# The end of layer 0: two closing norms taken by word, with the words on the partitions

## The chip, the cores and the metric

One core of a Trainium2 chip runs the whole program in one launch. The metric is the device time of the program in microseconds (us), lower is better. The engines of the core are TensorE (PE, with its weight loads as PEld), VectorE (DVE), ScalarE (ACT), GpSimd (POOL) and SyncE (SP), which here issues the DMAs. All data is float32 in the part that is changed.

## The reference

A two-layer language tower works on 2048 tokens with 128 features; each token is one of 64 words. Layer 0 sees a token only through its word and through the stretch of 256 tokens (of eight) in which it stands, because its attention treats each of eight stretches by itself. So after layer 0 there are only 8 x 64 = 512 different rows, and the kernel computes layer 0 for these 512 "words" and spreads the result to the 2048 tokens at the end. What matters here:

```
h = tok(x)                                  # row of the table for each token
h = h + attn0(layernorm(h))
h = h + moe0(layernorm(h))                  # in the kernel: hl, 512 columns
a = layernorm(h)            # eps 1e-5: (x - mean) / sqrt(var + eps)
...
h = h + attn1(a, ln_w, ln_b, ...)           # begins with
    xn = (a - mean(a)) * rsqrt(var(a) + 1e-6) * ln_w + ln_b
```

Layer 1 needs both h (it is added to later) and xn, each as 128 features on the partitions by 2048 tokens in the free dimension.

The mean of a is zero, and its variance is var / (var + 1e-5). The product of the two norms' factors is therefore 1 / sqrt(var * (1 + 1e-6) + 1e-5 * 1e-6), with a single root.

## The kernel before, in words

The program (`tower`) is a sequence of blocks. Each helper opens a scope, allocates its tiles and semaphores, and writes one program per engine; between blocks all engines meet at a barrier. Inside a block the order is fixed by the order in which each engine's instructions are written, and by explicit waits on semaphores. A scope's semaphores are cleared by GpSimd at the head of a later block (`clear_ended`).

In layer 0 the features lie on the partitions and the 512 words in the free dimension: hl is 128 x 512. The experts add their result to hl (L760). Then come three blocks:

- `norm_columns` "ln_d" from hl to ao and `norm_columns` "ln_e" from ao to xl. Each: a matmul with a matrix of 1/128 gives the mean of each column on all partitions (L210); VectorE subtracts it (L225); ScalarE squares (L217); a second matmul gives the variance (L212); ScalarE takes the root (L220); VectorE takes the reciprocal over 128 x 512 (L227) and multiplies (L230). With gamma and beta, L232 and L236 are used instead of L230. GpSimd writes the epsilon column (L206), after it has cleared the semaphores of the block before.
- `to_tokens` ("tok"). GpSimd clears in the onehot matrix (the word of each token, 128 x 2048) those entries that belong to the other stretch (L507), as two stretches of 64 words share 128 partitions. TensorE transposes hl and xl by 128 x 128 tiles (L513), VectorE and ScalarE copy the results to SBUF (L527, L535). Then for each of four chunks of 512 tokens TensorE multiplies the transposed words with the onehot chunk, once for h and once for xn (L521), and VectorE copies the chunk of h (L530) and ScalarE that of xn (L538) out of PSUM. h and xn have one PSUM bank each, so each chunk's matmuls wait for both copies of the chunk before.

After that `longhorn_inputs` begins layer 1: SyncE fetches the first weights (L1884), and TensorE multiplies xn with them (L1919). GpSimd clears semaphores and two small columns there (L1903). Layer 1 goes on with a scan (282 to 870 us of the span), a chain of 256 steps, and a product-key layer.

Of the kernel before, what the change touches and what calls it, by code (L numbers as in the profile page):

```python
# [9 lines left out]
ACT = mybir.ActivationFunctionType  # L10
ALU = mybir.AluOpType
AX_X = mybir.AxisListType.X

T = 2048
D = 128
VOCAB = 64
CH = 512
NCH = T // CH
# [34 lines left out]
def clear_ended(engine):  # L53

    for scope in Scope.ended:
        for sem in scope.sems:
            engine.sem_clear(sem)
        Scope.emptied.append(scope)
    Scope.ended = []
# [125 lines left out]
U = VOCAB  # L185
NP = CH
# [89 lines left out]
def attention_weights(s):  # L276

    return {n: s.sb(f"att_{n}", shape) for n, shape in dict(
        wq=[D, HEADS * D], wk=[D, HEADS * D], bq=[D, HEADS], bk=[D, HEADS], wv=[D, D], bv=[D, D], wo=[DH, HEADS, D],
        bo=[D, 1], masks=[D, 4], chooser=[MAXROWS, HEADS * NP]).items()}  # L280
# [5 lines left out]
def fetch_attention(sp, dram, k, loaded):  # L286
    for dst, src in ((k["wk"][:], "att_wk"), (k["wq"][:], "att_wq"), (k["bk"][:], "att_bk"), (k["bq"][:], "att_bq"),
                     (k["masks"][:], "att_masks"), (k["wv"][:], "att_wv"), (k["chooser"][SPLIT:], "att_chooser"),
                     (k["wo"][:].rearrange("p a b -> p (a b)"), "att_wo"), (k["bo"][:], "att_bo")):
        sp.dma_start(dst, dram[src]).then_inc(loaded, 16)  # L290
    sp.dma_start(k["bv"][:], dram["att_bv"].partition_broadcast(D)).then_inc(loaded, 16)
# [198 lines left out]
                                       op1=ALU.add).then_inc(S["out_stored"], 1)  # L490


def to_tokens(nc, ident, onehot, pairs):

    with Scope(nc, "tok") as s:
        turned = [s.sb(f"turned{x}", [D, NP]) for x in range(2)]
        turn_ps = s.ps("turn", [D, 2, CH])
        tok_ps = s.ps("tok", [D, 2, CH])
        cleared, turn_ready, turn_stored, tok_ready, stored = (
            s.sem(n) for n in ("cleared", "turn_ready", "turn_stored", "tok_ready", "stored"))  # L500
        by_head = lambda ap: ap.rearrange("p (c x t) -> p c x t", x=2, t=HT)
        with nc.Block() as block:
            @block.gpsimd
            def _(pool):
                clear_ended(pool)
                for x in range(2):
                    pool.memset(by_head(onehot[U * x:U * x + U, :])[:, :, 1 - x, :], 0.0).then_inc(cleared, 1)  # L507

            @block.tensor
            def _(pe):  # L510
                for x, (src, dst) in enumerate(pairs):
                    for q in range(NP // D):
                        mm = nc.tensor.transpose(turn_ps[:, x, q * D:(q + 1) * D], src[:, q * D:(q + 1) * D], ident[:])  # L513
                    mm.then_inc(turn_ready, 1)
                pe.wait_ge(cleared, 2)
                pe.wait_ge(turn_stored, 2)
                for c in range(NCH):
                    for x in range(2):
                        if c:
                            pe.wait_ge(stored, 2 * c)  # L520
                        nc.tensor.matmul(tok_ps[:, x, :], turned[x][:, c * D:(c + 1) * D], onehot[:, c * CH:(c + 1) * CH],  # L521
                                         start=True, stop=True).then_inc(tok_ready, 1)

            @block.vector
            def _(dve):
                dve.wait_ge(turn_ready, 1)
                nc.vector.tensor_copy(turned[0][:], turn_ps[:, 0, :]).then_inc(turn_stored, 1)  # L527
                for c in range(NCH):
                    dve.wait_ge(tok_ready, 2 * c + 1)
                    nc.vector.tensor_copy(pairs[0][1][:, c * CH:(c + 1) * CH], tok_ps[:, 0, :]).then_inc(stored, 1)  # L530

            @block.scalar
            def _(act):
                act.wait_ge(turn_ready, 2)
                nc.scalar.activation(turned[1][:], turn_ps[:, 1, :], ACT.Copy).then_inc(turn_stored, 1)  # L535
                for c in range(NCH):
                    act.wait_ge(tok_ready, 2 * c + 2)
                    nc.scalar.activation(pairs[1][1][:, c * CH:(c + 1) * CH], tok_ps[:, 1, :], ACT.Copy).then_inc(stored, 1)  # L538


def lay_out_attention(inp):
# [128 lines left out]
def fetch_expert(sp, dram, w, w_loaded, n):  # L670
    sp.dma_start(w[n % WB][:].rearrange("p b d -> p (b d)"), dram["moe_w"][n * D:(n + 1) * D, :]).then_inc(w_loaded[n % WB], 16)
# [1764 lines left out]
def tower(nc, dram, out):  # L2436

    with Scope(nc, "top") as s:
        h, xn = s.sb("h", [D, T]), s.sb("xn", [D, T])
        ones_over_d, ident = s.sb("ones_over_d", [D, D]), s.sb("ident", [D, D])  # L2440
        norms = s.sb("norms", [D, 6])
        norms_loaded = s.sem("norms_loaded")
        with Scope(nc, "l0") as a:
            onehot = a.sb("onehot", [D, T])
            words, xw = a.sb("words", [D, 2 * U]), a.sb("xw", [D, 2 * U])
            ao, hl, xl = (a.sb(n, [D, NP]) for n in ("ao", "hl", "xl"))
            comb_a, comb_b = a.sb("comb_a", [D, NP], BF16), a.sb("comb_b", [D, NP], BF16)
            att, att_loaded = attention_weights(a), a.sem("att_loaded")
            w_gate, row_masks, rt_loaded = a.sb("rt_w_gate", [D, EXPERTS]), a.sb("rt_masks", [D, 2]), a.sem("rt_loaded")
            moe_w = [a.sb(f"moe_w{b}", [D, 3, D]) for b in range(WB)]  # L2450
            moe_ident = a.sb("moe_ident", [D, EXPERTS])
            moe_loaded, moe_ident_loaded = [a.sem(f"moe_w{b}_loaded") for b in range(WB)], a.sem("moe_ident_loaded")

            def fetch_after_attention(sp):
                for n, name in enumerate(("att_gamma", "att_beta", "ln1_w", "ln1_b", "post_w", "post_b")):
                    sp.dma_start(norms[:, n:n + 1], dram[name]).then_inc(norms_loaded, 16)
                for dst, src in ((w_gate, "rt_gate"), (row_masks, "rt_masks")):
                    sp.dma_start(dst[:], dram[src]).then_inc(rt_loaded, 16)
                sp.dma_start(moe_ident[:], dram["moe_ident"]).then_inc(moe_ident_loaded, 16)
                for n in range(WB):  # L2460
                    fetch_expert(sp, dram, moe_w, moe_loaded, n)
                sp.wait_ge(norms_loaded, 16 * 6)

            embed(nc, dram["ids"], dram["table_t"], words, onehot,
                  first=((ones_over_d[:], dram["ones_over_d"]), (ident[:], dram["ident"])),
                  beside=lambda sp: fetch_attention(sp, dram, att, att_loaded))
            norm_columns(nc, "ln_a", words[:], xw[:], 2 * U, ones_over_d, 1e-5)
            attention0(nc, att, att_loaded, ident, xw, onehot, ao, beside=fetch_after_attention)
            norm_columns(nc, "ln_b", ao[:], hl[:], NP, ones_over_d, 1e-5, gamma=norms[:, 0:1], beta=norms[:, 1:2],
                         add_to=words[:, 0:U].unsqueeze(1).broadcast_to([D, HEADS, U]))  # L2470
            norm_columns(nc, "ln_c", hl[:], xl[:], NP, ones_over_d, 1e-5)
            router(nc, w_gate, row_masks, rt_loaded, ident, xl, comb_a, comb_b)
            experts(nc, dram, moe_w, moe_loaded, moe_ident, moe_ident_loaded, xl, hl, comb_a, comb_b)
            norm_columns(nc, "ln_d", hl[:], ao[:], NP, ones_over_d, 1e-5)
            norm_columns(nc, "ln_e", ao[:], xl[:], NP, ones_over_d, 1e-6, gamma=norms[:, 2:3], beta=norms[:, 3:4])
            to_tokens(nc, ident, onehot, ((hl, h), (xl, xn)))


        with Scope(nc, "l1a") as a:
# [23 lines left out]
            with Scope(nc, "l1t") as b:  # L2503
# [6 lines left out]
                turned = nc.dram_tensor("turned_scratch", [2, T, D], F32, kind="Internal").ap()  # L2510
# [23 lines left out]
            with Scope(nc, "l1f") as b:  # L2534
                xn = b.sb("xn", [D, T])
# [22 lines left out]
```

## Time and profile before

| | |
|---|---|
| median of 3 runs | 1726.69 us (1726.57 to 1728.9) |
| the profiled execution, its own time | 1729.31 us |
| its span | 1727.5 us |
| busy, share of the span | PE 70%, PEld 42%, DVE 79%, ACT 39%, POOL 51% |
| granted TensorE clock, mean over the span | 0.695 |

The span is divided into 40 slices in the page, and each digit is the busy share in tenths; the changed part lies in the sixth and seventh digit (216 to 302 us):

```profile
PE   4649967767878778778877777777777774634442
...
DVE  5743444669899898994588888888888885799996
ACT  3312115664654746441433333333333333122331
POOL 1000001059899898994246666666666661045544
PEclk9859978968988989888855555555555556756665
```

The clock row gives the TensorE clock that was granted, in tenths of 2.4 GHz; 5 is 1.2 GHz. Times in views are microseconds from the start of the span.

### The profile page before, as it was taken

To read this page: it belongs to the slowest core of one execution; us is meant where nothing else is said; L and a number is where in the kernel's file an instruction comes from. 1 tells how busy PE (TensorE), PEld (TensorE's weight loads), DVE (VectorE), ACT (ScalarE), POOL (GpSimd) and SP (SyncE) were. 2 spreads that over 40 slices of the span, in tenths; PEclk is the share of its full clock that TensorE was granted. 3 is DMA by queue.
4 is the path that set the end of the run, shared out by engine and by line. 5 is a ranking of instruction groups with operands and counts; after the bars stand their busy time and mean duration, and the time that the engine had idled before them with its cause. 6 is when DMAs were issued, how large, how long until landed. Compare 5 with 4: busy or idle time off the path is not lost. (4 is left out here: it accounts for less than half of the span.)

```text
span 1727.5 us, 30501 instructions
## 1 busy us (share of the span) xinstructions
PE 1214.1 (70%) x6899; PEld 723.6 (42%) x6904; DVE 1361.5 (79%) x6966; ACT 680.0 (39%) x1750; POOL 885.4 (51%) x1523
## 2 busy tenths in 40 slices
PE   4649967767878778778877777777777774634442
PEld 2114423213323233233566766766767762212221
DVE  5743444669899898994588888888888885799996
ACT  3312115664654746441433333333333333122331
POOL 1000001059899898994246666666666661045544
PEclk9859978968988989888855555555555556756665
DMA  2001201200000000003600000000000000000000
GB/s 84 1 0 55 64 18 27 59 9 1 0 1 0 1 0 1 0 1 81 98 1 6 0 6 2 4 6 0 6 6 0 6 0 8 1 4 5 6 7 7
DMA packets 73733, 25.12 MB, mean 15 GB/s; under 512 B 55764, under 2 KB 71110, under 8 KB 73462
## 3 DMA queue, kind: packets, MB, share of 16 engines
q1 hardware_dynamic: 73670, 24.48, 6.3%
q14 instruction: 47, 0.39, 0.1%
q8 instruction: 16, 0.26, 0.1%
HBM read 20.27 MB, written 4.19 MB: 14 GB/s over the span
## 5 line engine op out<-in xcount | busy, mean ns | idle before, releaser
L2328 DVE TENSOR_TENSOR_SCAN ls_st<-ls_a,ls_carry,ls_b_ps 128x512 f32<-128x512 f32 x192 | 234.8, 1266 | 25.3 <-ACT ls_a L2241 25.3
L2141 POOL TENSOR_TENSOR ls_qs<-ls_st,ls_qq 128x1024 f32<-128x1024 f32 x96 | 225.4, 2357 | 33.1 <-DVE ls_st L2328 18.0
L2180 PE MATMUL ls_y_ps<-ls_qs,top_ident 128*128 128x512 f32 x384 | 187.7, 638 | 5.0 <-POOL ls_qs L2141 4.8
L1612 ACT ACTIVATE tc_wb<-tc_state_ps 128x34 f32<-128x34 f32 x257 | 51.5, 200 | 323.6 <-PE tc_state_ps L1600 322.9
L2128 POOL TENSOR_TENSOR ls_a<-ls_sig,ls_nk 128x1024 f32<-128x1024 f32 x72 | 169.3, 2351 | 9.3 <-ACT ls_nk L2226 9.3
L1600 PE MATMUL tc_state_ps<-l1t_grad,l1t_up 128*64 128x17 f32 x1024 | 164.2, 268 | 0.0
L2241 ACT ACTIVATE ls_a<-ls_a 128x1024 f32<-128x1024 f32 x96 | 100.9, 1055 | 157.2 <-POOL ls_a L2128 116.1
L1600 PEld LDWEIGHTS tc_state_ps<-l1t_grad,l1t_up 128*64 128x64 f32 x1024 | 153.7, 227 | 0.0
L1588 PE MATMUL tc_p_ps<-tc_wb,l1t_ab 128*64 128x17 f32 x512 | 93.3, 263 | 74.9 <-DVE tc_wb L1688 72.3
L1454 POOL COPY l1t_raw<-l1t_kT 128x32 f32 (+1 forms) x66 | 13.9, 211 | 228.6 <-PE tc_state_ps L1600 228.6
L2180 PEld LDWEIGHTS ls_y_ps<-ls_qs,top_ident 128*128 128x128 f32 x384 | 82.2, 215 | 113.2 <-issue 104.5
L1581 PE MATMUL tc_p_ps<-tc_wb,l1t_kq 128*64 128x17 f32 x1024 | 107.3, 277 | 30.4 <-ACT tc_wb L1612 30.4
L2319 DVE TENSOR_TENSOR ls_b_ps<-ls_dx_ps,ls_kk 128x512 f32<-128x512 f32 x192 | 122.7, 687 | 0.0
L1566 PE MATMUL tc_gram_ps<-l1t_raw,l1t_kq 128*64 128x16 f32 x518 | 101.6, 277 | 17.9 <-POOL l1t_kq L1456 17.9
L1588 PEld LDWEIGHTS tc_p_ps<-tc_wb,l1t_ab 128*64 128x64 f32 x512 | 73.3, 203 | 95.0 <-issue 87.4
L1634 ACT ACTIVATE tc_tiny<-tc_sums,tc_tiny 64x1 f32<-64x1 f32 x256 | 99.2, 387 | 14.8
L931 PE MATMUL pk_wt_ps<-top_ident,pk_pair 128*50 128x128 f32 x64 | 17.5, 428 | 121.2 <-POOL pk_pair L896 121.2
L1594 PE MATMUL tc_p_ps<-tc_wb,l1t_ab 128*64 128x17 f32 x512 | 101.7, 279 | 0.0
L1581 PEld LDWEIGHTS tc_p_ps<-tc_wb,l1t_kq 128*64 128x64 f32 x1024 | 79.7, 207 | 51.0 <-ACT tc_wb L1612 51.0
L1473 POOL TENSOR_TENSOR l1t_up<-l1t_rows,l1a_head_rows 64x128 f32<-64x128 f32 x264 | 97.3, 395 | 0.1
L2168 PE MATMUL ls_red_ps<-ls_yg,l1s_w_red 128*128 128x512 f32 x48 | 41.5, 960 | 77.8 <-DVE ls_yg L2337 77.8
L1591 PE MATMUL tc_p_ps<-l1t_z_part,l1t_ab 128*64 128x17 f32 x512 | 95.9, 268 | 0.0
(448 smaller groups left out, 3651.4 us busy)
## 6 DMA issues: line engine op xcount, KB each, us to landing
l_moe_w<-in_moe_w SPq DMA_DIRECT2D x34, 192.0 KB, 2.3
turned_scratch<-tp_token SPq DMA_DIRECT2D x8, 256.0 KB, 3.9
l1t_rows<-turned_scratch SPq DMA_DIRECT2D x8, 256.0 KB, 5.3
emb_ids_i<-in_ids SPq DMA_DIRECT2D x1, 1024.0 KB, 4.8
l1t_raw<-in_cos SPq DMA_DIRECT2D x4, 256.0 KB, 3.4
l1t_tokens<-in_sin SPq DMA_DIRECT2D x4, 256.0 KB, 3.9
hidden_scratch<-l1t_zbar SPq DMA_DIRECT2D x8, 128.0 KB, 3.2
l1t_tokens<-hidden_scratch SPq DMA_DIRECT2D x8, 128.0 KB, 2.1
```

Of the source, the lines that this page charges most:

```text
L1566: nc.tensor.matmul(gram_ps[j // 2][:, j % 2, :], lhs, raw[b][:, j].rearrange("p a b -> p (a b)"), start=(j % 2 == 0), stop=(j % 2 == 1), s ...
L1581: nc.tensor.matmul(p_ps[pb][rows_, 0:EXT], kq[b][:, j, half, :], wb[j % 2][:, 0, :], start=True, stop=False, skip_group_check=True)
L1588: nc.tensor.matmul(p_ps[pb][0:RW, 0:EXT], ab[b][:, j, 0:RW], wb[j % 2][:, 1, :], start=False, stop=False, skip_group_check=True)
L1594: nc.tensor.matmul(p_ps[pb][RW:D, 0:EXT], ab[b][:, j, RW:D], wb[j % 2][:, 1, :], start=False, stop=False, skip_group_check=True)
L1600: mm = nc.tensor.matmul(state_ps[half * RW:half * RW + RW, 0:EXT], up[b][:, j, heads].rearrange("p a b -> p (a b)"), grad[j % 2][:], start ...
L1634: nc.scalar.activation(tiny[:, 4:5], sums[:, 0:1], ACT.Identity, scale=tiny[:, 1:2], bias=sums[:, 2:3]).then_inc(S["factor_done"], 1)
L2128: nc.gpsimd.tensor_tensor(a_[p][:], wide(sig[k % 2][:]), nk2[:, 2 * p:2 * p + 2, :], ALU.mult).then_inc(S["pool_a_ready"], 1)
L2141: nc.gpsimd.tensor_tensor(qs[n % QS][:], st[n % ST][:], qq[:, 2 * p:2 * p + 2, :], ALU.mult).then_inc(S["qs_ready"], 1)
L2180: mm = nc.tensor.matmul(y_ps[:], ident[:], qs[n % QS][:, j, :], start=False, stop=(p == PAIRS_N - 1 and j == 1))
L2241: nc.scalar.activation(a_[n % PAIRS_N][:], a_[n % PAIRS_N][:], ACT.Copy, bias=1.0).then_inc(S["a1_ready"], 1)
L2319: V.tensor_tensor(b_ps[:, j, :], dx_ps[:], kk[:, 2 * p + j, :], ALU.mult).then_inc(S["b_ready"], 1)
L2328: V.tensor_tensor_scan(st[n % ST][:, j, :], a_[p][:, j, :], b_ps[:, j, :], carry[:, k % NT, 2 * p + j:2 * p + j + 1], ALU.mult, ALU.add).t ...
```

## The change

The two norm blocks and the old `to_tokens` become one block. hl is transposed first, so that the words lie on the partitions (128 words x 4 tiles of 128 features). ScalarE copies the transposed tiles to SBUF in two halves of two tiles. The norms are then taken by word, along the free dimension: VectorE sums (`reduce_sum`), scales the sum by -1/128 and adds this negative mean; ScalarE squares with the negative mean as bias and with an accumulator output (`accum_out`), which gives the sum of squares as one column per tile, and takes the root of two columns at once, with scale (1 + 1e-6)/128 and bias 1e-5 * 1e-6; VectorE takes the reciprocal of two columns and multiplies. TensorE spreads the plain words to h in four matmuls (banks 0 to 3) and then the scaled words to xn in four (banks 4, 5, 0, 1), where the last two wait for the copies of h out of banks 0 and 1. gamma and beta are applied by ScalarE when it evacuates xn, where the features lie on the partitions again. At the head of the block ScalarE takes a root of one column, whose result is not used. GpSimd writes epsilon, then clears the onehot's entries, and clears old semaphores last. The block has 15 semaphores, the old `to_tokens` had 5 and each norm 9.

```
--- before.py
+++ after.py
@@ -490,52 +490,103 @@
                                        op1=ALU.add).then_inc(S["out_stored"], 1)
 
 
-def to_tokens(nc, ident, onehot, pairs):
-
+def to_tokens(nc, ident, onehot, src, scale, shift, h, xn):
+
+    EPS_1, EPS_2 = 1e-5, 1e-6
     with Scope(nc, "tok") as s:
-        turned = [s.sb(f"turned{x}", [D, NP]) for x in range(2)]
-        turn_ps = s.ps("turn", [D, 2, CH])
-        tok_ps = s.ps("tok", [D, 2, CH])
-        cleared, turn_ready, turn_stored, tok_ready, stored = (
-            s.sem(n) for n in ("cleared", "turn_ready", "turn_stored", "tok_ready", "stored"))
+        words, centred, scaled, squares = (s.sb(x, [D, NP]) for x in ("words", "centred", "scaled", "squares"))
+        total, nmean, var, rstd = (s.sb(x, [D, NCH]) for x in ("total", "nmean", "var", "rstd"))
+        eps = s.sb("eps", [D, 1])
+        turn_ps, tok_ps = s.ps("turn", [D, 2, CH]), s.ps("tok", [D, 6, CH])
+        S = {n: s.sem(n) for n in ("cleared eps_set turn_ready words_ready total_ready nmean_ready centred_ready var_ready "
+                                   "std_ready rstd_ready scaled_ready h_ready x_ready h_stored x_stored").split()}
         by_head = lambda ap: ap.rearrange("p (c x t) -> p c x t", x=2, t=HT)
+        half = lambda ap, k: ap[:, 2 * k * D:(2 * k + 2) * D]
+        pair = lambda ap, k: ap[:, 2 * k:2 * k + 2]
+        wide = lambda ap, k: pair(ap, k).unsqueeze(2).broadcast_to([D, 2, D])
+        by_tile = lambda ap: ap.rearrange("p (t d) -> p t d", d=D)
+        cols = lambda c: slice(c * CH, (c + 1) * CH)
+        bank = lambda x, c: tok_ps[:, c if x == 0 else (4 + c) % 6, :]
         with nc.Block() as block:
             @block.gpsimd
             def _(pool):
+                pool.memset(eps[:], EPS_1 * EPS_2).then_inc(S["eps_set"], 1)
+                pool.wait_ge(S["eps_set"], 1)
+                for x in range(2):
+                    pool.memset(by_head(onehot[U * x:U * x + U, :])[:, :, 1 - x, :], 0.0).then_inc(S["cleared"], 1)
                 clear_ended(pool)
-                for x in range(2):
-                    pool.memset(by_head(onehot[U * x:U * x + U, :])[:, :, 1 - x, :], 0.0).then_inc(cleared, 1)
 
             @block.tensor
             def _(pe):
-                for x, (src, dst) in enumerate(pairs):
-                    for q in range(NP // D):
-                        mm = nc.tensor.transpose(turn_ps[:, x, q * D:(q + 1) * D], src[:, q * D:(q + 1) * D], ident[:])
-                    mm.then_inc(turn_ready, 1)
-                pe.wait_ge(cleared, 2)
-                pe.wait_ge(turn_stored, 2)
+                for k in range(2):
+                    for t in range(2):
+                        mm = nc.tensor.transpose(turn_ps[:, k, t * D:(t + 1) * D], src[:, (2 * k + t) * D:(2 * k + t + 1) * D],
+                                                 ident[:])
+                    mm.then_inc(S["turn_ready"], 1)
+                pe.wait_ge(S["cleared"], 2)
                 for c in range(NCH):
-                    for x in range(2):
-                        if c:
-                            pe.wait_ge(stored, 2 * c)
-                        nc.tensor.matmul(tok_ps[:, x, :], turned[x][:, c * D:(c + 1) * D], onehot[:, c * CH:(c + 1) * CH],
-                                         start=True, stop=True).then_inc(tok_ready, 1)
+                    pe.wait_ge(S["words_ready"], c // 2 + 1)
+                    nc.tensor.matmul(bank(0, c), words[:, c * D:(c + 1) * D], onehot[:, cols(c)], start=True,
+                                     stop=True).then_inc(S["h_ready"], 1)
+                for c in range(NCH):
+                    pe.wait_ge(S["scaled_ready"], c // 2 + 1)
+                    if c >= 2:
+                        pe.wait_ge(S["h_stored"], c - 1)
+                    nc.tensor.matmul(bank(1, c), scaled[:, c * D:(c + 1) * D], onehot[:, cols(c)], start=True,
+                                     stop=True).then_inc(S["x_ready"], 1)
+
+            @block.scalar
+            def _(act):
+                act.wait_ge(S["eps_set"], 1)
+                nc.scalar.activation(rstd[:, 0:1], eps[:], ACT.Sqrt)
+                for k in range(2):
+                    act.wait_ge(S["turn_ready"], k + 1)
+                    nc.scalar.activation(half(words, k), turn_ps[:, k, 0:2 * D], ACT.Copy).then_inc(S["words_ready"], 1)
+                for k in range(2):
+                    act.wait_ge(S["nmean_ready"], k + 1)
+                    for t in range(2 * k, 2 * k + 2):
+                        x = nc.scalar.activation(squares[:, t * D:(t + 1) * D], words[:, t * D:(t + 1) * D], ACT.Square,
+                                                 bias=nmean[:, t:t + 1], accum_out=var[:, t:t + 1])
+                    x.then_inc(S["var_ready"], 1)
+                    act.wait_ge(S["var_ready"], k + 1)
+                    nc.scalar.activation(pair(rstd, k), pair(var, k), ACT.Sqrt, scale=(1.0 + EPS_2) / D,
+                                         bias=eps[:]).then_inc(S["std_ready"], 1)
+                for c in range(NCH):
+                    act.wait_ge(S["x_ready"], c + 1)
+                    nc.scalar.activation(xn[:, cols(c)], bank(1, c), ACT.Identity, scale=scale,
+                                         bias=shift).then_inc(S["x_stored"], 1)
 
             @block.vector
             def _(dve):
-                dve.wait_ge(turn_ready, 1)
-                nc.vector.tensor_copy(turned[0][:], turn_ps[:, 0, :]).then_inc(turn_stored, 1)
+                V = nc.vector
+
+                def centre(k):
+                    dve.wait_ge(S["words_ready"], k + 1)
+                    V.reduce_sum(pair(total, k), by_tile(half(words, k)), AX_X).then_inc(S["total_ready"], 1)
+                    dve.wait_ge(S["total_ready"], k + 1)
+                    V.tensor_scalar(pair(nmean, k), pair(total, k), -1.0 / D, None, ALU.mult).then_inc(S["nmean_ready"], 1)
+                    dve.wait_ge(S["nmean_ready"], k + 1)
+                    V.tensor_tensor(by_tile(half(centred, k)), by_tile(half(words, k)), wide(nmean, k),
+                                    ALU.add).then_inc(S["centred_ready"], 1)
+
+                def scale_rows(k):
+                    dve.wait_ge(S["std_ready"], k + 1)
+                    V.reciprocal(pair(rstd, k), pair(rstd, k)).then_inc(S["rstd_ready"], 1)
+                    dve.wait_ge(S["rstd_ready"], k + 1)
+                    V.tensor_tensor(by_tile(half(scaled, k)), by_tile(half(centred, k)), wide(rstd, k),
+                                    ALU.mult).then_inc(S["scaled_ready"], 1)
+
+                def keep(c):
+                    dve.wait_ge(S["h_ready"], c + 1)
+                    V.tensor_copy(h[:, cols(c)], bank(0, c)).then_inc(S["h_stored"], 1)
+
+                centre(0)
+                centre(1)
+                dve.wait_ge(S["centred_ready"], 2)
+                scale_rows(0)
+                scale_rows(1)
                 for c in range(NCH):
-                    dve.wait_ge(tok_ready, 2 * c + 1)
-                    nc.vector.tensor_copy(pairs[0][1][:, c * CH:(c + 1) * CH], tok_ps[:, 0, :]).then_inc(stored, 1)
-
-            @block.scalar
-            def _(act):
-                act.wait_ge(turn_ready, 2)
-                nc.scalar.activation(turned[1][:], turn_ps[:, 1, :], ACT.Copy).then_inc(turn_stored, 1)
-                for c in range(NCH):
-                    act.wait_ge(tok_ready, 2 * c + 2)
-                    nc.scalar.activation(pairs[1][1][:, c * CH:(c + 1) * CH], tok_ps[:, 1, :], ACT.Copy).then_inc(stored, 1)
+                    keep(c)
 
 
 def lay_out_attention(inp):
@@ -2471,9 +2522,7 @@
             norm_columns(nc, "ln_c", hl[:], xl[:], NP, ones_over_d, 1e-5)
             router(nc, w_gate, row_masks, rt_loaded, ident, xl, comb_a, comb_b)
             experts(nc, dram, moe_w, moe_loaded, moe_ident, moe_ident_loaded, xl, hl, comb_a, comb_b)
-            norm_columns(nc, "ln_d", hl[:], ao[:], NP, ones_over_d, 1e-5)
-            norm_columns(nc, "ln_e", ao[:], xl[:], NP, ones_over_d, 1e-6, gamma=norms[:, 2:3], beta=norms[:, 3:4])
-            to_tokens(nc, ident, onehot, ((hl, h), (xl, xn)))
+            to_tokens(nc, ident, onehot, hl, norms[:, 2:3], norms[:, 3:4], h, xn)
 
 
         with Scope(nc, "l1a") as a:
```

## Rows read from the trace of the kernel before

**Rows 1.** Timeline, 234 to 277 us: start, duration, engine, line, operation, idle before.

```profile
234.98 0.69 DVE L760 TENSOR_TENSOR l_hl<-l_hl,moe_out_ps 128x512 f32<-128x512 f32 x1 [1.22 <-PE moe_out_ps L723]
...
235.99 1.10 PE L210 MATMUL ln_d_mean_ps<-l_hl,top_ones_over_d 128*128 128x512 f32 x2 [1.05 <-PEq L686]
236.59 0.10 POOL L206 MEMSET ln_d_eps<- 128x1 f32 x1 [101.87 <-SPq L202]
237.12 0.69 DVE L225 TENSOR_TENSOR ln_d_centred<-l_hl,ln_d_mean_ps 128x512 f32<-128x512 f32 x1 [1.46 <-PE ln_d_mean_ps L210]
237.84 0.63 ACT L217 ACTIVATE ln_d_squared<-ln_d_centred 128x512 f32<-128x512 f32 x1 [5.81 <-DVE ln_d_centred L225]
...
240.68 1.28 ACT L220 ACT_TABLE_LOAD   x1 [2.21 <-PE ln_d_var_ps L212]
241.97 0.69 ACT L220 ACTIVATE ln_d_std<-ln_d_var_ps,ln_d_eps 128x512 f32<-128x512 f32 x1
242.69 3.35 DVE L227 RECIPROCAL ln_d_rstd<-ln_d_std 128x512 f32<-128x512 f32 x1 [4.88 <-ACT ln_d_std L220]
...
258.45 1.08 PE L513 MATMUL tok_turn_ps<-top_ident,l_hl 128*128 128x128 f32 x4 [5.80 <-PEq L202]
259.05 1.95 POOL L507 MEMSET l_onehot<- 64x1024 f32 x2 [11.26 <-SPq L502]
...
261.17 3.75 PE L521 MATMUL tok_tok_ps<-l_onehot,tok_turned 128*128 128x512 f32 x4 [0.78 <-ACT tok_turned L535]
262.16 0.34 PEld L521 LDWEIGHTS tok_tok_ps<-l_onehot,tok_turned 128*128 128x128 f32 x1 [0.52 <-issue]
263.01 0.34 PEld L521 LDWEIGHTS tok_tok_ps<-l_onehot,tok_turned 128*128 128x128 f32 x1 [0.52 <-issue]
...
266.14 0.19 PEld L521 LDWEIGHTS tok_tok_ps<-l_onehot,tok_turned 128*128 128x128 f32 x1 [0.24 <-issue]
266.57 0.19 PEld L521 LDWEIGHTS tok_tok_ps<-l_onehot,tok_turned 128*128 128x128 f32 x1 [0.24 <-issue]
...
272.97 0.60 ACT L538 ACTIVATE top_xn<-tok_tok_ps 128x512 f32<-128x512 f32 x1 [2.07 <-PE tok_tok_ps L521]
273.83 0.33 SPq L1884 DMA_DIRECT2D li_w_in<-in_lh_in  x1
...
276.00 5.25 PE L1919 MATMUL li_xl_ps<-top_xn,li_w_in 128*128 128x512 f32 x8 [3.06 <-DMA li_w_in<-in_lh_in]
```

**Rows 2.** Busy time by stretch (PE, PEld, DVE, ACT, POOL), granted TensorE clock, DMA share, GB/s.

```profile
237.00:240.00 3.00, 1.56 (x3) 0.50 (x2) 0.69 (x1) 0.63 (x1) 0.00 (x0) 0.70 0.00 0
261.00:264.00 3.00, 2.83 (x4) 1.18 (x4) 0.69 (x1) 0.02 (x1) 0.00 (x0) 0.50 0.02 5
264.00:267.00 3.00, 2.31 (x5) 0.68 (x4) 0.23 (x1) 0.60 (x1) 0.00 (x0) 0.75 0.00 0
278.00:280.00 2.00, 2.00 (x5) 0.92 (x4) 0.00 (x0) 1.03 (x2) 0.00 (x0) 0.71 0.68 183
282.00:870.00 588.00, 450.09 (x1026) 189.40 (x1026) 484.21 (x618) 314.71 (x509) 416.49 (x224) 0.85 0.10 19
```

**Rows 3.** Groups by form, whole span: shapes, count, busy us, mean ns, idle before.

```profile
L1294 ACT ACTIVATE gn_sc<-gn_sc,tp_nmx 128x138 f32<-128x138 f32 x16 | 6.3, 400 | 1.8 <-DVE tp_nmx L1358 1.8
...
L971 ACT ACTIVATE pk_tokens<-pk_out_ps 128x128 f32<-128x128 f32 x16 | 4.4, 278 | 18.9 <-PE pk_out_ps L941 18.9
...
L1739 ACT ACTIVATE tf_scaled<-tf_turn_ps,l1t_b_col,l1t_g_col 128x512 f32<-128x512 f32 x4 | 3.1, 773 | 2.7 <-PE tf_turn_ps L1795 2.7
L1294 ACT ACTIVATION_READ_ACCUMULATOR gn_sc<-gn_sc,tp_nmx 128x1 f32 x16 | 3.0, 190 | 0.0
...
L1621 ACT ACTIVATE tc_tiny<-l1t_grad 64x1 f32<-64x1 f32 x1 | 0.2, 203 | 0.0
...
L648 DVE TENSOR_REDUCE rt_total<-rt_left 128x4 f32<-128x256 f32 x1 | 0.4, 420 | 0.0
...
L650 DVE RECIPROCAL rt_total<-rt_total 128x4 f32<-128x4 f32 x1 | 0.2, 178 | 0.0
```

## The prediction

> **What bounds the kernel now.** I read the page's slices first, only to place the change: it lies between 234 and 274 us of the span, where no engine is above seven tenths busy (the sixth and seventh slice). Then I read this stretch in order of time [rows 1], the granted clock in it [rows 2], and last the durations that nearby operations have elsewhere [rows 3].
>
> In the timeline the reader is to see one chain with nothing beside it. The experts' last addition into hl runs 234.98 to 235.67 on VectorE. Every next instruction waits for the one before on another engine: mean matmul 235.99, centring 237.12, squares 237.84, a table load 240.68, root 241.97, a reciprocal of 3.35 us at 242.69, and the same again for the second norm [rows 1]. The tokens' part begins with the transposes at 258.45, its last copy (ScalarE, 272.97) ends at 273.57, and the next stage's first DMA is issued at 273.83 [rows 1]. So from 235.67 to 273.57, 37.9 us, all is on the path: what the new block takes less than 37.9 us is the gain. The next stage starts with a weight fetch issued by SyncE after the block, and TensorE gets it at 276.00 [rows 1]; nothing of that fetch is under way before the block ends, so the whole stage simply moves, and with it all behind it.
>
> **What goes.** Two norm blocks (ln_d, ln_e), each with mean, centring, square, variance, root and reciprocal over 128x512, and the block boundaries (the last write 235.67 to the first matmul 235.99 shows about 0.3 us for one [rows 1]). The two transposed copies, and the four rounds in which TensorE waits for both evacuations of the round before, because both outputs had only one bank each. I don't sum these parts: since the chain is serial, the stage's 37.9 us are their sum. I build the new block's own time from 235.67.
>
> **The new chain, step by step.**
>
> 1. Block entry 0.3 us: engines start at 235.97. TensorE transposes hl at once; four transposes took 1.08 us at 258.45 [rows 1], so two take 0.65 us at most. Cost on the path nothing, since step 2 hides it until 237.8; without that cover it would be 0.65.
>
> 2. ScalarE can't copy the words yet: it first waits for the epsilon column, then loads the root's table and takes one root. The memset of epsilon now stands ahead of the semaphore clearing. Before, with nine clears ahead, it ran at 236.59, and TensorE entered at 235.99 [rows 1]; so it starts between 236.0 and 236.6, and I take 236.1 as the clears are behind it now. It lasts 0.10, and a handoff costs between 0.03 (VectorE to ScalarE, 237.12 + 0.69 = 237.81 to 237.84) and 0.17 (GpSimd to TensorE, 261.00 to 261.17) [rows 1]; I take 0.1. Load 236.3 to 237.58 (1.28, and the root behind it starts 0.01 after its end [rows 1]). The root of a column 0.20 [rows 3]. ScalarE is free at 237.8.
>
> 3. Copy of the first half of the words, PSUM 128x256: between 0.28 (128x128) and 0.60 (128x512, row 272.97) [rows 1, 3]; by length 0.38. First half 238.16, second 238.5. Queued behind the load on ScalarE are these copies, the squares and all xn evacuations; TensorE and VectorE both wait for the first of them.
>
> 4. TensorE also needs the onehot cleared: GpSimd starts at about 236.25 (it waits for its own epsilon memset), two memsets 1.95 us [rows 1], and the handoff: 238.3. That is the later one by 0.1. The first h spread starts at 238.3. The clearing of semaphores that came first now follows these memsets, beside the spreads.
>
> 5. Eight spreads of 128x512, two passes each, are now the chain. A pass takes 0.85 at half clock (weight loads 262.16 and 263.01) and 0.43 at full (266.14 and 266.57) [rows 1]. TensorE is at full clock until 237.4 to 238.2 in the old trace: 237 to 240 has a mean grant of 0.70, in the two levels 1.2 us at 2.4 GHz and 1.8 us at 1.2 GHz [rows 2]. There it had run 1.1 us of matmuls just before; in the new block it runs only two transposes, so I expect 1.2 GHz at 238.3. The rise: after 276.00 the weights stream without a gap, and 278 to 280 has 0.71 [rows 1, 2], that is a rise near 279.2, with four passes done at half. In the tokens' part four passes at half ran from 261.17 (0.50 for 261 to 264), and 264 to 267 has 0.75, a rise near 265.5 [rows 1, 2]. So I take four passes at half, 3.4 us, and twelve at full, 5.16 us: issue ends at 246.86, and the last pass lands a little later: at half the four passes from 261.17 took 3.75 against 4 x 0.85 = 3.40, a tail of 0.35 [rows 1], at full I take half of it, 0.17. The spreads are done at 247.03. Bounds: all sixteen full 6.9 us, all half 13.6 us.
>
> 6. Last evacuation of xn with scale and bias columns, 128x512 from PSUM: 0.77 [rows 3], not the 0.60 of the old copy [rows 1]. With a handoff of 0.03 the block ends at 247.83. The three evacuations before it fit in the 0.86 us per spread, and h leaves through VectorE at 0.69.
>
> **What is hidden under the spreads.** The norm by word must deliver its first half when the fifth spread could start, 238.3 + 3.4 + 1.7 = 243.4. VectorE: sum of 128x256 0.42, a small scaling 0.18 as the reciprocal of 128x4 (the nearest small row), centring 0.43 by length from the sum's row [rows 3], with three handoffs of 0.03: 1.1 per half from 238.2, so the negative means stand at 238.9 and 240.0 and both centrings are done at 240.4. ScalarE: a square of 128 elements with bias and accumulator is 0.40 plus a read of 0.19 [rows 3], at most 1.2 per pair, and a root of two columns between 0.20 (one column [rows 3]) and 0.69 (512 columns [rows 1]), taken as 0.3, near the short one: 240.4 for the first half and 242.0 for the second. VectorE again: reciprocal 0.18, scaling 0.43, three handoffs: first half 241.1, second 242.6. Slack 2.3 us for the first, 2.5 for the second (needed at 245.1). The old reciprocal over 512 columns, 3.35 us, has become one over two columns, since the words lie on the partitions. Bank reuse: spread seven needs bank 0 free; VectorE copies h after the scaling, so 243.3 and 244.0, wanted at 245.1 and 246.0. The slack here is 1.8, the smallest. If this cover is gone, each late microsecond beyond it goes to the end one for one.
>
> 7. Behind the block: fifteen semaphores instead of five are cleared on GpSimd by the next stage. Nine clears delayed its memset by 0.6 (236.59 against 235.99 [rows 1]), so ten more cost about 0.7; nothing there is wanted before TensorE starts, 2.2 us after the DMA issue (273.83 to 276.00 [rows 1]). No cost; without that cover 0.7.
>
> **Sum.** The old end is 273.57, the new 247.83: 25.7 us less. The profiled execution took 1729.31 in all, so it would take 1703.6; the median shown is 2.6 lower, and I carry the difference over: 1726.69 - 25.7 = 1701.0.
>
> One rule speaks against step 2. The trace shows the load 1.28 us long with the root directly behind it [rows 1]. The Trainium skill, "ScalarE: Activation LUTs", section "What ACT_TABLE_LOAD costs", gives a switch of tables 1.28 us of load and about 1.38 us of drain, 2.66 us in all. By that, an estimate from the page, the copies would come 1.4 us later and the sum 1702.4. Here the load follows an idle ScalarE before and after the change, and in the trace no drain stands behind it.
>
> **Rivals.** (a) The clock never falls: for it, 237 to 238.2 still at full [rows 2], against it the small work before 238.3. The spreads take 6.9 us, the end is 246.15, the time 1699.3. (b) The clock stays at half throughout the block: for it, the two half-clock stretches from 258.45 to 264.92, 6.5 us with one gap [rows 1]; against it, the new spreads have no gaps. 13.6 us of spreads, end 238.3 + 13.6 + 0.35 + 0.81 = 253.06, the time 1706.2. (c) ScalarE or the norm chain is late: the first copy by up to 1.4 us (memset behind other work, slow handoffs), or the norm by more than its slack of 1.8 to 2.5. The time 1702.4. (d) The change doesn't do what it says, the path's gain being given back: something that the next stage waits for comes at a fixed time. Against: its weights are requested only after the block [rows 1]. The time stays at 1726.7. (e) Slower: the earlier, lighter passage leaves TensorE at a lower clock in the long scan, 282 to 870, where it is busy 450 of 588 us at a mean grant of 0.85 [rows 2]. That work is 450 x 0.85 = 383 us at full. TensorE would become the bound once the mean grant is under 383 / 588 = 0.65, and the 25.7 us are eaten at 383 / 614 = 0.62. At 0.60 the scan would take 638 us, 50 more, and the kernel 1751. Against it: each restart in the timeline climbs back within a few microseconds.
>
> **How the numbers follow.** Forecast 0.71, with its own range 1699.8 to 1703 (the spread of the rise by two passes either way, 0.8 us, and of steps 2 to 4 by 0.6, and the 0.1 to 2.2 us by which runs of one kernel lie apart); (a) 0.10, (b) 0.11, (c) 0.06, (d) 0.01, (e) 0.01. The range 1698.8 to 1706.3 runs from (a) to (b). A change of 0.2%, 3.5 us, is about what can be told from none; all but (d) and (e) are faster: 0.98, 0.01, 0.01.
>
> **What would show it.** In the profile after: the table load at 236.3, first copy of words done at 238.2, the first spread at 238.3; its weight loads 0.85 apart for four passes and 0.43 after; no idle of TensorE among the eight spreads; scaled halves at about 241 and 242.6; the next stage's first DMA near 248.1, and from there on the old intervals. The forecast is wrong if TensorE waits for scaled rows or for a bank, if the clock does otherwise than step 5 says, or if the stages behind don't keep their lengths.

## The result, and the profile after

| | before | after |
|---|---|---|
| median, first comparison | 1727.78 us (4 runs, 1726.57 to 1728.9) | 1698.64 us (4 runs, 1696.83 to 1700.11) |
| the profiled execution, its own time and span | 1729.31, 1727.5 us | 1698.02, 1696.2 us |
| median of all runs of this study | 1727.84 us (45 runs, 1723.44 to 1732.79) | 1699.27 us (15 runs, 1696.53 to 1702.6) |

The ratio of the first comparison is 0.9831, with a 95% interval of 0.9814 to 0.9848; two later ones gave 0.9843 (0.983 to 0.9857) and 0.9842 (0.9826 to 0.9858). The change saves 28.6 us by the medians of all runs. The forecast was 25.7 us less and 1701.0 us, with a range down to 1698.8: the first median fell 0.16 us below the range, and the median of all fifteen runs lies inside it. The direction was right, the gain was forecast 3 us too small.

The new block in the timeline of the changed kernel (start, duration, engine, line, operation, idle before and what ended it):

```profile
234.24 0.69 DVE L811 TENSOR_TENSOR l_hl<-l_hl,moe_out_ps 128x512 f32<-128x512 f32 x1 [1.22 <-PE moe_out_ps L774]
235.21 0.10 POOL L513 MEMSET tok_eps<- 128x1 f32 x1 [100.94 <-POOLq L737]
235.21 1.28 ACT L541 ACT_TABLE_LOAD   x1 [3.92 <-PEq L737]
...
235.37 1.95 POOL L516 MEMSET l_onehot<- 64x1024 f32 x2
236.50 0.20 ACT L541 ACTIVATE tok_rstd<-tok_eps 128x1 f32<-128x1 f32 x1
236.61 0.64 ACT L544 ACTIVATE tok_words<-tok_turn_ps 128x256 f32<-128x256 f32 x2
...
237.37 5.27 PE L529 MATMUL tok_tok_ps<-l_onehot,tok_words 128*128 128x512 f32 x8 [1.49 <-POOL l_onehot L516]
...
239.32 0.43 DVE L576 TENSOR_TENSOR tok_scaled<-tok_centred,tok_rstd 128x256 f32<-128x256 f32 x1
...
240.21 0.43 DVE L576 TENSOR_TENSOR tok_scaled<-tok_centred,tok_rstd 128x256 f32<-128x256 f32 x1
240.55 1.96 DVE L581 COPY top_h<-tok_tok_ps 128x512 f32<-128x512 f32 x3
...
242.47 3.60 PE L535 MATMUL tok_tok_ps<-l_onehot,tok_scaled 128*128 128x512 f32 x8
...
243.53 3.35 ACT L556 ACTIVATE top_xn<-tok_tok_ps,top_norms 128x512 f32<-128x512 f32 x4 [3.56 <-PE tok_tok_ps L535]
...
247.15 0.33 SPq L1935 DMA_DIRECT2D li_w_in<-in_lh_in  x1
```

hl is done at 234.93 and the last copy ends at 246.88: 11.95 us, where [rows 1] show 37.9. The eight spreads follow each other without idle; scaled words are there at 239.75 and 240.64, ahead of the spreads that read them. The new block did what the diff says.

The clock by stretch (length, then PE, PEld, DVE, ACT and POOL busy, the granted clock, DMA): the block, the wait for the first weights, and layer 1's first stage up to the first square of its projection.

```profile
234.93:246.88 11.95, 9.33 (x20) 4.02 (x20) 5.69 (x14) 7.38 (x18) 1.99 (x3) 0.86 0.01 2
246.88:248.97 2.09, 0.00 (x0) 0.00 (x0) 0.00 (x0) 0.01 (x1) 0.26 (x3) 1.00 0.15 37
248.97:295.16 46.19, 40.85 (x91) 16.43 (x92) 28.13 (x12) 37.96 (x37) 7.29 (x5) 1.00 0.29 78
```

The same stage in a later profile of the kernel before; its block is the upper line:

```profile
235.46:273.37 37.91, 18.93 (x32) 6.58 (x32) 13.47 (x12) 6.90 (x10) 2.09 (x4) 0.64 0.00 1
275.79:325.18 49.39, 44.05 (x91) 17.62 (x92) 28.13 (x12) 38.33 (x38) 5.57 (x5) 0.93 0.28 73
```

Here is what the forecast did not have. The stage behind the block has the same 91 matmul records, but a grant of 1.00 instead of 0.93, and takes 46.19 instead of 49.39 us. Each column below is worked out from the end of L760 (L811) in hl, the last copy to xn, the first matmul of layer 1 and its first square:

| profile | block | entry | first stage | behind it |
|---|---|---|---|---|
| before | 37.90 | 2.43 | 49.42 | 1402.08 |
| before_b | 38.75 | 2.78 | 47.89 | 1401.90 |
| before_c | 37.91 | 2.42 | 49.39 | 1402.12 |
| after | 11.95 | 2.09 | 46.19 | 1401.04 |
| after_again | 11.78 | 2.15 | 47.88 | 1399.04 |
| after_c | 12.07 | 2.27 | 46.19 | 1400.99 |
| after_d | 12.03 | 2.23 | 46.19 | 1400.87 |
| mean, before less after | 26.2 | 0.4 | 2.3 | 1.5 |

### The profile page after: what moved, and what is told of

Read it like the earlier page. It is cut to its first block and busy times, and to the rows that moved or that the text cites. A ratio compares the mean times of both kernels' runs of the same rounds, so it can differ in the third digit from the quotient of the medians.

```text
span 1696.2 us, 30457 instructions
## 1 busy us (share of the span) xinstructions
PE 1193.6 (70%) x6887; PEld 715.4 (42%) x6892; DVE 1354.3 (80%) x6968; ACT 679.6 (40%) x1758; POOL 885.1 (52%) x1522
```

## The experiments

**The unchanged kernels again.** after_again, after_c and after_d are the changed kernel, before_b and before_c the kernel before, without an edit. They ask how far the columns of the table move by themselves.

> The changed kernel, unaltered. What is asked is layer 1's first stage, from its first matmul to the first square of its projection: 49.4 us in the profile of before (two stretches at 1.2 GHz, 5.25 and 5.36 us for eight passes), 46.2 us in that of after (none). Theory A, the shorter block hands TensorE over at 2.4 GHz and the gain there is the change's own: again 46.2 us, ratio 0.983. Rival B, whether the clock falls in the two idle gaps is chance and each kernel has both cases: the stage takes 46.2, 47.7 or 49.4 us from run to run, and the gain that belongs to the change is the block's 26.0 us, ratio 0.985.

Measured: 1700.79 us (5 runs, 1696.53 to 1702.6), stage 47.88.

> The changed kernel, unaltered, for a third profile and five more times. Theory: block 11.8 to 12.0, stage 46.2 or 47.9, at times 49.4; median between 1698.6 and 1700.8, so that the first four runs were at the low side of its scatter. Rival: 1698.6 again, and the gain is 29 us.

Measured: 1699.20 us (5 runs, 1697.33 to 1702.34), block 12.07, stage 46.19.

> As after_c, a fourth profile of the changed kernel: block 11.8 to 12.0, stage 46.2 or 47.9 us.

Measured: 1698.36 us (one run), block 12.03, stage 46.19.

> The kernel before, unaltered, for a second profile of it. What is asked is how its parts scatter: block 37.9 us, entry to the next stage 2.4, layer 1's first stage 49.4, all behind it 1402.1 in the first. Theory (clock falls by chance in idle gaps): the block and the stage move by steps of 1 to 2 us, what is behind by some us. Rival: before always has 49.4, so that 3.2 us of the gain in the stage are the change's.

Measured: 1727.73 us (one run), block 38.75, stage 47.89.

> As before_b, a third profile of the kernel before: block 37.9 to 38.8, stage 46.2 to 49.4 if chance, always 49.4 if not.

Measured: 1729.11 us (one run), block 37.91, stage 49.39.

The stage takes 46.2, 47.9 or 49.4 us, in steps of 1.6 to 1.7. Each step is one burst of eight passes that takes 5.2 to 5.4 us instead of 3.7: four of its passes run at 1.2 GHz, 0.85 us apart instead of 0.43. There are two places for it, both behind an idle gap of TensorE, the wait for the first weights (2.9 to 3.4 us) and the wait for the first silu (2.26 us, here in the kernel before; the mean grant over the 5.20 us from 291.44 is 0.67):

```profile
291.44 5.36 PE L1929 MATMUL li_xd_ps<-l1s_xc,li_w_x 128*120 128x512 f32 x8 [2.26 <-ACT l1s_xc L1975]
```

That a fall is not tied to a place in the program is seen in two profiles whose times agree to 0.03 us. The first three lines are the changed kernel (after_again), the other three one without the early root (below), on TensorE:

```profile
247.78 3.70 PE L1970 MATMUL li_xl_ps<-top_xn,li_w_in 128*128 128x512 f32 x8 [2.96 <-DMA li_w_in<-in_lh_in]
...
255.75 3.67 PE L1970 MATMUL li_xl_ps<-top_xn,li_w_in 128*128 128x512 f32 x8 [0.30 <-ACT li_xl L2016]
261.68 5.36 PE L1980 MATMUL li_xd_ps<-l1s_xc,li_w_x 128*120 128x512 f32 x8 [2.26 <-ACT l1s_xc L2026]
```

```profile
247.75 3.70 PE L1969 MATMUL li_xl_ps<-top_xn,li_w_in 128*128 128x512 f32 x8 [2.87 <-DMA li_w_in<-in_lh_in]
...
255.73 3.67 PE L1969 MATMUL li_xl_ps<-top_xn,li_w_in 128*128 128x512 f32 x8 [0.30 <-ACT li_xl L2015]
261.66 3.67 PE L1979 MATMUL li_xd_ps<-l1s_xc,li_w_x 128*120 128x512 f32 x8 [2.26 <-ACT l1s_xc L2025]
```

The same burst behind the same gap takes 5.36 us in one and 3.67 in the other, and in the other three profiles of the changed kernel itself it takes 3.66 or 3.67. So rival B of the expectation holds in part: it differs from execution to execution. But not evenly: of the gaps that the seven profiles of the two kernels hold, five of six ended in a fall before and one of eight after. With the edited kernels below that have no fillers it is six of eight before and two of fourteen after.

**Is it the clock, and what is it worth?** before_warm and after_warm put two matmuls whose results are overwritten into each gap.

```
+                def fill():
+                    for c in range(2):
+                        nc.tensor.matmul(xd_ps[:, c, :], xn[:, 0:XD], xn[:, c * CH:(c + 1) * CH], start=True, stop=True)
+                fill()
                 for i in range(NT):
                     take_in(i)
                     if i == 2:
+                        fill()
                         pe.wait_ge(S["x_loaded"], 64)
```

> The kernel before, with the same fillers in both gaps. Theory A (before always enters the stage after a fall of the clock): the stage takes 46.2 instead of 49.4 us and the time is 3.2 us less than before, ratio 0.998. Rival B (a fall only in some executions): 1 to 2 us less in the median. If the stage's length has nothing to do with the clock in the gaps: 49.4 us as before, no gain.

Measured: 1725.91 us (11 runs), ratio 0.9982 (0.9973 to 0.9991), stage 46.19. The fillers (L1936) and the bursts behind them:

```profile
273.60 1.95 PE L1936 MATMUL li_xd_ps<-top_xn 128*120 128x512 f32 x4 [0.94 <-PEq L502]
276.03 3.70 PE L1919 MATMUL li_xl_ps<-top_xn,li_w_in 128*128 128x512 f32 x8 [0.48 <-DMA li_w_in<-in_lh_in]
...
287.82 1.95 PE L1936 MATMUL li_xd_ps<-top_xn 128*120 128x512 f32 x4
```

At 276.00 the kernel before needed 5.25 us for the same eight passes [rows 1]. The ratio is 3.1 us less, with an interval of 1.6 to 4.7; the two medians, 1728.07 and 1725.91, are 2.2 us apart. With the idle time filled the stage has the 46.19 us of the changed kernel, so the length of the stage is the clock's doing.

> The changed kernel, with two idle matmuls of 128x512 (results overwritten) in each of the two gaps of TensorE in layer 1's first stage, 2.1 and 2.3 us. Theory A (the clock is already full there in after): no change of the stage, 46.2 us, and of the time, within 0.5 us. Rival B (the clock falls there in some executions): the stage is 46.2 us here in each, and the median is 0.5 to 2 us below after_again. If the fillers collide with the stage's own matmuls: up to 1.7 us slower.

Measured: 1698.64 us (5 runs, 1697.17 to 1700.91), ratio 0.983 (0.9817 to 0.9843), stage 46.18. That is 0.6 us under the changed kernel's 1699.27 of all runs, and 2.2 us under after_again, which was timed beside it. Both lie within the scatter of five runs (1696.53 to 1702.6), so these runs don't show what the fillers are worth here.

**The banks on the old kernel.** The norms stay as they were; only the spreads get six banks.

```
-        tok_ps = s.ps("tok", [D, 2, CH])
+        tok_ps = s.ps("tok", [D, 6, CH])
+        bank = lambda x, c: tok_ps[:, (2 * c + x) % 6, :]
...
-                        if c:
-                            pe.wait_ge(stored, 2 * c)
+                        if c == 3:
+                            pe.wait_ge(stored_x[x], 1)
```

> The kernel before with its two column norms kept, and only the spread changed: h and xn of three chunks have six PSUM banks, the fourth chunk waits for the copies of the first. Theory: from the first spread on, sixteen passes without a gap, some five at 0.85 us and eleven at 0.43, last copy 0.77 after: 9.8 us instead of 12.4, so 2.6 us less in all. Rival: the copies of 0.69 and 0.60 us per chunk hold the spreads back, gain under 1 us.

Measured: 1723.86 us (10 runs), ratio 0.9978 (0.9969 to 0.9988), 3.8 us less. The block takes 34.70 us, 3.5 less than the mean of the three profiles before (38.19). Of the 3.5, 0.6 lie ahead of the first spread, where nothing was edited: it starts 24.55 us after hl here and in before_b, and 25.50 in before and before_c, whose first variance matmuls take 2.07 us instead of 1.12. From the first spread to the last copy it is 10.15 us, against 12.40 in before and before_c and 14.20 in before_b; the banks are worth 2.3 us against the first two, near the 2.6 expected, and 4.1 against the third. All sixteen passes are one burst, and behind them comes only the copy of the last chunk:

```profile
259.08 9.51 PE L523 MATMUL tok_tok_ps<-l_onehot,tok_turned 128*128 128x512 f32 x16 [0.78 <-ACT tok_turned L537]
```

**The banks on the new kernel, taken away.** One bank for h and one for xn, each chunk behind both copies of the chunk before.

```
-        bank = lambda x, c: tok_ps[:, c if x == 0 else (4 + c) % 6, :]
+        bank = lambda x, c: tok_ps[:, x, :]
...
                     pe.wait_ge(S["words_ready"], c // 2 + 1)
+                    if c:
+                        pe.wait_ge(S["h_stored"], c)
+                        pe.wait_ge(S["x_stored"], c)
```

(and the spread of xn inside the same loop, behind that of h)

> The changed kernel, with one PSUM bank for h and one for xn and the spreads of a chunk behind both copies of the chunk before, as in the kernel before. Theory: a round costs two spreads of 0.86 us, a tail, and ScalarE's 0.77, 2.8 us in all; the first round ends near 8 us after hl, three more follow: the block takes 15.9 instead of 11.9 us, 4 us slower, and of the 26 us saved in the block 22 belong to the norms by word. Rival: the spreads' six banks are worth 2.6 us as on the old kernel, 14.5 us.

Measured: 1706.09 us (4 runs), ratio 0.9869 (0.9854 to 0.9884). The block takes 18.32 us, 6.4 more than the 11.96 of the four profiles of the changed kernel; I expected 4. The first round ends 7.8 us after hl as expected (near 8); the second takes 4.7 us instead of 2.8, and the last two 2.9 each. The clock in it says why. Below, its first round, then the second, then the last two:

```profile
236.20:242.00 5.80, 4.44 (x5) 1.32 (x6) 3.40 (x11) 3.01 (x11) 0.00 (x0) 0.50 0.00 0
242.00:245.50 3.50, 3.47 (x4) 0.86 (x3) 0.69 (x1) 0.00 (x0) 0.00 (x0) 0.50 0.02 5
245.50:252.00 6.50, 3.91 (x8) 1.35 (x8) 1.38 (x2) 2.22 (x3) 0.00 (x0) 0.97 0.00 0
```

TensorE stays at 1.2 GHz through the first two rounds, and between them it is idle for 0.96 us for the copy; with six banks it had risen 3.4 us after the first spread. So in this profile a wait on a bank costs twice, itself and the clock. It need not: the kernel before, with the same kind of wait, has its second round at 1.2 GHz in before_b, below, and at 2.4 GHz in before and before_c, where it takes 1.98 us.

```profile
263.57 3.78 PE L521 MATMUL tok_tok_ps<-l_onehot,tok_turned 128*128 128x512 f32 x4 [0.69 <-ACT top_xn L538]
```

By the two runs, of the 26.2 us of the block the norms by word are 19.9 (38.19 to 18.32) and the banks 6.4, where the six banks on the old norms came to 3.5. The 6.4 is not the banks alone, though. The edit also moves the first spread of xn ahead of three spreads of h, where the norm no longer hides: it waits for the scaled words until 238.68, 0.74 us after it could have followed (236.24 and two passes of 0.85).

**What sets the start of the spreads.** In the changed kernel TensorE's first spread waits for the clearing of the onehot (1.49 idle, released by L516). after_no_preload takes away the root whose result isn't used:

```
                 act.wait_ge(S["eps_set"], 1)
-                nc.scalar.activation(rstd[:, 0:1], eps[:], ACT.Sqrt)
```

> The changed kernel without the root whose result isn't used, so that the table is loaded ahead of the first real root. Theory: the words are copied 1.3 us earlier, but the first spread waits for the onehot's clearing and starts 2.4 us after hl as before; the load of 1.28 us then lies ahead of the root, under the spreads; the block keeps 11.9 us. Rival: the load on the norm's chain delays the scaled words beyond the fifth spread: up to 1.3 us longer.

Measured: 1699.44 us (one run), the first spread 2.43 us after hl as before, block 11.78. The first theory holds in this one profile: the load fits on either side of the copies.

```profile
234.35 1.94 POOL L516 MEMSET l_onehot<- 64x1024 f32 x2
234.75 0.66 ACT L543 ACTIVATE tok_words<-tok_turn_ps 128x256 f32<-128x256 f32 x2 [4.47 <-PE tok_turn_ps L523]
...
235.62 0.70 DVE L566 TENSOR_SCALAR tok_nmean<-tok_total 128x2 f32<-128x2 f32 x1
236.35 0.50 PEld L529 LDWEIGHTS tok_tok_ps<-l_onehot,tok_words 128*128 128x128 f32 x2 [1.72 <-POOL l_onehot L516]
```

after_early removes the clearing from the block and puts the copies first:

```
 (experts, GpSimd, behind the copy into pick)
+                pool.wait_ge(S["pick_ready"], 1)
+                for x in range(2):
+                    pool.memset(onehot[...][:, :, 1 - x, :], 0.0).then_inc(S["onehot_cleared"], 1)
 (to_tokens)
-                pe.wait_ge(S["cleared"], 2)
...
 ScalarE: the two copies of words, then the wait for eps and the root of one column
```

> The changed kernel with the onehot's entries cleared by GpSimd during the experts, and with ScalarE's copies of the words ahead of the first root and its table load. Theory: in the changed kernel the first spread waits for the clearing (237.36, 0.43 us after the first copy of words, which itself waits for load and root). Now it starts when the first copy is done, about 1.1 us after hl instead of 2.4, the norm is still ready in time, and the block takes 10.6 instead of 11.9 us: 1.3 us less. Rival: the norm by word, whose table load comes later now, becomes the bound, TensorE waits ahead of the fifth spread, and the block keeps 11.9 us.

Measured: block 9.33 us, 2.6 less than the changed kernel, twice what I expected.

```profile
236.53 0.66 ACT L539 ACTIVATE tok_words<-tok_turn_ps 128x256 f32<-128x256 f32 x2 [4.40 <-PE tok_turn_ps L521]
236.97 3.70 PE L526 MATMUL tok_tok_ps<-l_onehot,tok_words 128*128 128x512 f32 x8 [0.25 <-ACT tok_words L539]
237.21 1.28 ACT L541 ACT_TABLE_LOAD   x1
...
240.11 0.42 DVE L573 TENSOR_TENSOR tok_scaled<-tok_centred,tok_rstd 128x256 f32<-128x256 f32 x1
...
240.59 3.70 PE L532 MATMUL tok_tok_ps<-l_onehot,tok_scaled 128*128 128x512 f32 x8
```

The first spread starts 1.20 us after hl instead of 2.43, and now TensorE has been idle only 0.25 us since its transposes: the clock doesn't fall, and eight passes take 3.70 us instead of 5.27. The rival is right in a small part: scaled words arrive at 240.53, and the fifth spread, whose weight load waited for them, starts at 240.59. Without the wait it would have started near 240.4 (236.97 and eight passes of 0.43), so the norm now holds the spreads back by about 0.2 us, and the block did not keep its 11.9. In whole runs it can't be seen: 1700.17 us (5 runs, 1697.28 to 1702.03), ratio 0.9833 (0.982 to 0.9847). Its profile has 1404.96 us behind the stage, 4.5 more than the mean of the changed kernel, which swallows the 2.6; what that part's scatter comes from was not followed.

> after_early with the fillers in the two idle gaps of layer 1's first stage. Theory: block 10.6 us and stage 46.2 us in each execution, so 1.3 us less than after_warm, and the lowest median of all, near 1697. Rival: no difference from after_early beyond its scatter.

Measured: 1697.07 us (5 runs, 1692.61 to 1698.81), ratio 0.9818 (0.9804 to 0.9831), block 9.34, stage 46.19. This is the lowest median, 2.2 us under the changed kernel's 1699.27; its interval still overlaps that of after_warm, so that the block's 2.6 us and the stage rest on the profiles more than on the times.

## Why the prediction was right or wrong

- **The old block as one serial chain, 37.9 us**: held (37.91 and 38.75 in two more profiles). The 38.75 is the clock again: a second round of spreads that takes 1.8 us longer (3.78 instead of 1.98), less 0.95 us of the first variance matmuls.
- **Steps 1 and 2, ScalarE's start**: the load began 0.28 us after hl, not 0.63. It was issued beside the memset of epsilon, at 235.21, and only the root behind it needed the column. ScalarE was free 1.77 us after hl, 2.1 forecast. This gained nothing, as step 4 was the later one. The rule of the Trainium skill ("ScalarE: Activation LUTs", section "What ACT_TABLE_LOAD costs", 1.38 us of drain beside the load) did not show on the path: load 235.21, root at 236.50.
- **Step 4, the onehot**: first spread 2.44 us after hl, 2.63 forecast.
- **Step 5, the clock in the spreads**: as forecast. The mean grant of the block is 0.86; the first eight passes took 5.27 us, which is four at 0.85 and four at 0.43 and the tail (5.10 to 5.40 in the other three profiles). Rivals (a) and (b) fell. So did (c), as the first spread came sooner than forecast and none waited for scaled words or a bank, (d), as the time moved, and (e), as what lies behind the first stage, the scan in it, did not get longer.
- **Step 6**: block 11.95 us against 12.16. The four profiles give 11.96 and, with 38.19 for the three of before, 26.2 us of gain where the sum had 25.7; the 0.8 us by which before_b's block is longer make 0.3 of it.
- **The norm hidden under the spreads**: scaled words 4.8 and 5.7 us after hl (5.4 and 6.9 forecast); I had taken accumulator reads end to end, but they overlap the next square (237.67, 238.07).
- **Step 7**: the next stage was not held up by fifteen clears; the entry got 0.4 us shorter, 2.2 instead of 2.5. No run shows why.
- **The step that failed**: "so the whole stage simply moves, and with it all behind it". I had this stage's first burst in front of me, 5.25 us for eight passes from 276.00, and used it to price the rise of the clock inside the new block, but kept it as a constant behind the block. It isn't: behind both gaps the clock falls in some executions and not in others, 1.6 us each. The stage is 2.3 us shorter in the mean of the profiles, and with the entry's 0.4 and the block's 26.2 this makes 28.9, beside 28.6 measured by the medians. That the two agree so closely is partly luck: the profiled executions themselves are 30.7 us apart (means of 1728.72 and 1698.05), and the rest of that is the 1.5 us behind the stage and 0.3 ahead of hl.
- **The range** had only bounds from inside the block. Its low end, 1698.8, lay 0.5 us under rival (a), the block with the clock at full (1699.3); the clock in the stage behind, worth up to 3.2 us, was left out. The base was also from three runs, 1726.69 against 1727.84 for all. With the later base the forecast would have been 1702.1, farther from what was measured, so the low base hid a part of the miss; the gain, 25.7 against 28.6, shows all of it.

What stays open: why the gaps behind the new block so seldom end in a fall (one in eight against five in six). An unbroken burst ahead of the first gap is not enough for it: before_six_banks and after_early have such a burst as well, and the first burst of the stage took 6.60 and 5.40 us in them. A rival that no run tests is the length of the first gap. In all profiles without fillers it was 3.06 to 3.13 us in the four that ended in a fall, and 2.85 to 3.08 in the six of new kernels that did not, so that a shorter wait for the weights may be a part of it; but before_b had 3.42 us and no fall, and the second gap, 2.26 or 2.27 us in every profile, fell in all three of the kernel before and in one of four of the changed kernel. Open too are the 1.5 us behind the first stage, seen in the profiles; the timed medians don't ask for them.

## What to carry to other kernels

Transpose first and take a norm along the free dimension where the transposed form is needed anyway: the reciprocal over 512 columns becomes one over two, and the means need no matmul. Count what the new schedule does to TensorE's clock outside the change as well: each burst behind an idle gap of 2.3 to 3.4 us was here a term of the sum with two values, 3.7 and 5.3 us (once 6.6), and such a term belongs in the range. Waits on PSUM banks are best judged with the clock beside them: the block differed by 3.5 us on one kernel and 6.4 on the other, in the second with the clock and an exposed norm among them.

## What was not expected of the hardware

- A VectorE operation of two columns, L566, took 0.70 us in after_no_preload (235.62 to 236.32), and 0.17 in the changed kernel. In the one it ran beside GpSimd's memset, which ended at 236.29; in the other the memset was over. The sum of 128x256 at 235.17 was not slowed (0.42 in both). The Trainium skill, "SBUF — State Buffer", section "SBUF: two separate sides", has VectorE and GpSimd share a port pair as an exclusive lock: of a GpSimd operation and a VectorE operation in a mode that uses both ports, the one that starts first holds the pair until it is done and the other blocks. The trace doesn't show in which mode L566 ran, but its times agree: it took 0.53 us more and ended 0.03 us behind the memset.
- Two profiles of kernels that differ in one small root on ScalarE (after_again and after_no_preload), with the same TensorE work at the same times to 0.03 us, had different clocks behind the same gap of 2.26 us; the changed kernel alone had both cases in its four profiles.
